# Routing of a mixture of experts taken out of a convolution loop and done in one piece behind it

**Trace summary.** One profiled execution on the slowest core, in us unless ns is written; L12 is line 12 of the kernel. 1 busy time (PEld: TensorE's weight loads), 2 busy tenths in 40 slices (PEclk: granted clock), 3 DMA queues, 4 the chain that ended last, 5 costly groups with the idle time before them and its releaser, 6 DMA issues. The chain is left out here.

```text
span 2202.9 us, 28187 instructions
## 1 busy us (share of the span) xinstructions
PE 1967.4 (89%) x10217; PEld 1469.8 (67%) x10218; DVE 1145.3 (52%) x1717; ACT 782.7 (36%) x1340; POOL 439.7 (20%) x378
## 2 busy tenths in 40 slices
PE   2788888889689999999979989897699999999996
PEld 2333333333478888888857877676589898789875
DVE  4777787776332323233246586766444444444442
ACT  2366666667421212121122332222333233333331
POOL 3112222100000000000017756462210202220211
PEclk7799999999799999999989999898799999999998
DMA  6333233330110100000037977673342424442431
GB/s 188 63 68 64 59 64 75 62 62 2 58 58 0 57 0 17 41 0 19 19 98 197 237 201 196 167 203 122 124 111 103 117 72 130 130 128 72 132 92 20
DMA packets 90756, 199.84 MB, mean 91 GB/s; under 512 B 16632, under 2 KB 26968, under 8 KB 90616
## 3 DMA queue, kind: packets, MB, share of 16 engines
q1 hardware_dynamic: 80072, 176.88, 28.9%
q0 software_dynamic: 8960, 18.89, 4.5%
q10 hardware_dynamic: 1584, 2.36, 0.5%
HBM read 151.14 MB, written 23.33 MB: 79 GB/s over the span
## 5 line engine op out<-in xcount | busy, mean ns | idle before, releaser
L360 ACT ACTIVATE a_weights<-a_score_ps 128x512 f32<-128x512 f32 x468 | 254.1, 595 | 162.3 <-PE a_score_ps L615 153.7
L445 DVE TENSOR_REDUCE a_maxima<-a_ring 128x2 f32<-128x1024 f32 x256 | 300.4, 1219 | 20.1 <-PE a_ring L587 20.1
L1665 PE MATMUL c_y<-c_toeplitz,c_kv_hi 128*128 128x512 f32 (+2 forms) x768 | 223.7, 373 | 3.3 <-ACT c_v_t L1446 1.3
L961 DVE TENSOR_TENSOR f_inter<-f_silu,f_gu_ps 128x512 f32<-128x512 f32 x64 | 44.0, 688 | 320.3 <-ACT f_silu L880 320.3
L2049 DVE TENSOR_TENSOR e_inter<-e_silu,e_unit 128x320 f32<-128x320 f32 (+1 forms) x88 | 50.9, 578 | 270.3 <-PE e_unit L2119 209.8
L880 ACT ACTIVATE f_silu<-f_gu_ps 128x512 f32<-128x512 f32 x64 | 38.3, 598 | 378.6 <-PE f_gu_ps L1003 378.6
L2119 PE MATMUL e_unit<-e_x_hi,e_gu_hi 128*128 (+1 forms) x704 | 158.9, 348 | 11.2 <-issue 8.7
L1665 PEld LDWEIGHTS c_y<-c_toeplitz,c_kv_hi 128*128 128x128 f32 x768 | 142.5, 200 | 37.3 <-issue 10.6
L1499 POOL TENSOR_TENSOR c_kv<-c_v_t,r_raw 128x512 f32<-128x512 f32 x128 | 142.5, 1124 | 121.5 <-PE c_y L1669 115.0
L1971 POOL DMA_INDIRECT out<-e_y,r_add_rows x40 | 62.9, 1573 | 514.1 <-DVE e_y L2066 504.9
L2119 PE MATMUL e_unit<-e_x_hi,e_gu_lo 128*128 (+1 forms) x704 | 158.9, 348 | 0.0
(11 more groups left out here) (270 smaller groups left out, 3686.9 us busy)
## 6 DMA issues: line engine op xcount, KB each, us to landing
r_raw<-in_experts SPq DMA_DIRECT2D x64, 768.0 KB, 4.4
r_raw<-in_ctx_heads SPq DMA_DIRECT2D x128, 256.0 KB, 4.9
c_toeplitz<-k_split SPq DMA_DIRECT2D x32, 512.0 KB, 7.2
f_raw<-in_ffn SPq DMA_DIRECT2D x16, 768.0 KB, 6.6
a_ctx_raw<-in_ctx SPq DMA_DIRECT2D x8, 512.0 KB, 3.3
a_stack0q<-a_qk_hi SPq DMA_DIRECT2D x64, 64.0 KB, 2.3
a_stack1k<-a_qk_hi SPq DMA_DIRECT2D x64, 64.0 KB, 2.3
a_stack1q<-a_qk_hi SPq DMA_DIRECT2D x64, 64.0 KB, 2.3
```

The source lines that it names most:

```text
L360: act.activation(weights[:, step % 2, 2 * u + half, :], score_ps[:, (2 * pair + half) % BANKS, :], ACT.Exp, scale=SCALE).then_inc(exp_done, 1)
L445: dve.tensor_reduce(maxima[:, h // 8, :, h % 8 // 2, tc], unit_banks(("max", m, i)), AX.X, ALU.max).then_inc(taken, 1)
L961: dve.tensor_tensor(inter[:, par, :], silu[:, par, :], gu_ps[:, bank(g, t, m), 1, :], ALU.mult).then_inc(mult_done, 1)
L1665: pe.matmul(y[:, mc * P:T], products[:, h % 2, mc, cols], toeplitz[:, slot, part, 0:T - mc * P], start=(mc == k == 0), stop=False)
```

**Starting point.**

| what | before |
|---|---|
| median of 3 runs | 2208.36 us |
| the profiled execution's own time, its span | 2204.63 us, 2202.9 us |
| mean granted clock of TensorE, share of full speed | 0.939 |
| TensorE busy | 1967.4 us, 89% of the span |
| VectorE busy | 1145.3 us, 52% |
| ScalarE busy | 782.7 us, 36% |
| GpSimd busy | 439.7 us, 20% |
| convolution, first and last weighed product | 1165.43 us, 1529.07 us |
| first expert product | 1571.21 us |

**Reference program.**

```python
x = x + cross_attention(layernorm(x), ctx)           # 16 heads
x = x + w_down(silu(w_gate(x_n)) * w_up(x_n))        # x_n = layernorm(x), hidden 2048
# gated long convolution: channels h (32), heads i, j (8 each)
kv = v[b, h, i, None, :] * x2[b, h, None, j, :]      # v = layernorm(x), x1 = x2 = ctx
y = causal_conv(kv, k[h]) + kv * skip                # length 512
x = x + einsum('bhijl,bhil->bhjl', y, x1)
# mixture of experts: 8 experts, the best 2 of a row
logits = einsum('bsd,de->bse', layernorm(x), gate)
weights, picks = top_k(logits, 2); weights = softmax(weights)
x = x + sum_over_picks(weight * wo[e](silu(w0[e](x_n)) * w1[e](x_n)))
```

**Modification.** The loop no longer routes groups of four tiles. The first 14 tiles are chosen together in the last channel, and counted, placed and marked in the block behind the loop, in which the last two tiles follow as a second part; the table grows in one accumulation. The first expert's rows are gathered in that block, and the first expert's turns on TensorE move behind its branch. At the convolution's entry ScalarE takes the root ahead of the high part of `k`, VectorE builds its 0/1 matrices ahead of the reciprocal, and the three high parts of channel 0 move forward. The last down product of the second stage releases each of its four tiles by itself. Three scratch tiles of the convolution now lie in the tile of gathered rows.

```diff
 # second stage, last down product and its addition
-    mm.then_inc(down_done, 1)
+        if last:
+            mm.then_inc(tile_full, 1)
+    if not last:
+        mm.then_inc(down_done, 1)
 ...
+            if last:
+                dve.wait_ge(tile_full, tb + 1)
 ...
-ROUTE_GROUPS = TILES // GROUP_TILES
+MOST = TILES - 2
+PARTS = (slice(0, MOST), slice(MOST, TILES))
 # convolution, entry
+            ln.rstd_scalar(act)
             act.wait_ge(k_in, 16)
             act.activation(k_hi[:, :], k_raw[:, :], ACT.Copy).then_inc(k_hi_done, 1)
-            ln.rstd_scalar(act)
 ...
+        FIRST_HIGH = (HALF_TILES + 2, HALF_TILES + 3, HALF_TILES + 6)
 ...
-                if n >= TILES - SPLIT:
-                    high(0, n - TILES + SPLIT)
+                if n in FIRST_HIGH:
+                    high(0, FIRST_HIGH.index(n))
 ...
-            ln.rstd_vector(dve, residual)
+            norm_aggregate(dve, ln.stats, ln.meanvar, ln.aggr_done, range(TILES))
+            dve.wait_ge(ln.const_ready, 5)
+            for par in range(2):
+                dve.tensor_reduce(pick[:, par, :, par, :], ln.ident[:, :].rearrange("p (b i j) -> p b j i", b=2, i=NH), AX.X, ALU.add).then_inc(picks_done, 1)
 ...
+            dve.tensor_copy(eights[:, :].rearrange("p (g j) -> p g j", j=NH), of_eight[:, :].unsqueeze(2).broadcast_to([P, P // NH, NH])).then_inc(picks_done, 1)
+            dve.wait_ge(ln.std_done, 1)
+            dve.reciprocal(ln.rstd[:, :], ln.std[:, :]).then_inc(ln.rstd_done, 1)
 # convolution, loop over h, VectorE
-                g = group_at(h, CHOOSE)
-                if g is not None:
-                    router.choose(dve, g, 0)
-                g = group_at(h, PLACE)
-                if g is not None:
-                    router.place(dve, g)
+                if h == H - 1:
+                    router.choose(dve, 0, 0)
                 weigh(h, 2)
 ...
-                    router.choose(dve, g, 1)
 ...
-                    router.weigh(dve, g)
-                    router.carry(dve, g)
-                    router.combine(dve, g)
 ...
-                    router.take_table(dve, g)
+                if h == H - 1:
+                    router.choose(dve, 0, 1)
 ...
-                    router.mark(dve, g, 0)
-                    router.mark(dve, g, 1)
+                if h == H - 1:
+                    router.sum_ahead(dve)
 # convolution, loop over h, TensorE
-                    router.count_tokens(pe, g)
 ...
-                    router.grow_table(pe, g, 0)
-                    router.grow_table(pe, g, 1)
 # block behind the loop, GpSimd
+            pool.wait_ge(rows_ready, 1)
+            routing.gather(pool, xn_rows, 0)
 # block behind the loop, VectorE
+            router.place(dve, 0, router.book)
+            router.take_logits(dve, logits_ps, last)
+            router.choose(dve, 1, 0)
+            router.choose(dve, 1, 1)
+            for k in range(2):
+                mark_tiles(0, k)
+                mark_low(0, k)
+            router.weigh(dve, 0)
+            for k in range(2):
+                hold(0, k, 1, router.share[:, k, PARTS[0]])
+            router.place(dve, 1, rest_ps)
+            router.weigh(dve, 1)
+            for k in range(2):
+                mark_tiles(1, k)
+                hold(1, k, 1, router.share[:, k, PARTS[1]])
+                mark_low(1, k)
 ...
+            router.combine(dve)
 # block behind the loop, TensorE
+            pe.wait_ge(marked, 5)
+            grow(0, 0)
+            pe.wait_ge(marked, 6)
+            grow(0, 1)
+            pe.wait_ge(marked, 12)
+            grow(1, 0)
+            grow(1, 1).then_inc(table_full, 1)
 # experts
-                gather(0)
                 pool.memset(y[:, ST - 1, :], 0.0).then_inc(y_ready, 1)
 ...
-                for k in range(TURNS):
+                    if is_first(e):
+                        for k in range(TURNS):
```

More of the change, by code:

```diff
@@ L933, in _, with add @@
                 split_wd(2, 0)
-                def add(g, t):
-                    dve.wait_ge(down_done, (NB * g + t + 1) * MC)
+                def add(g, t, last=False):
+                    if not last:
+                        dve.wait_ge(down_done, (NB * g + t + 1) * MC)
                     for tb in range(TB):
+                        if last:
+                            dve.wait_ge(tile_full, tb + 1)
                         tile = residual[:, t * TB + tb, :]
@@ L981, in _ @@
                 group(groups - 1, False)
-                add(groups - 1, NB - 1)
+                add(groups - 1, NB - 1, last=not experts)
                 if next_stats is not None:
@@ L1005, in up, with down @@
                     mm.then_inc(up_full, 1)
-                def down(n, m):
+                def down(n, m, last=False):
                     par = m % 2
@@ L1031, in _ @@
                         down(n - (m == 0), (m - 1) % MC)
-                down(groups * NB - 1, MC - 1)
+                down(groups * NB - 1, MC - 1, last=not experts)
 ROWS = P // B
-GROUP_TILES = 4
-ROUTE_GROUPS = TILES // GROUP_TILES
+MOST = TILES - 2
+PARTS = (slice(0, MOST), slice(MOST, TILES))
+PAD = 8
 def mixed_rows(tensor, n):
@@ L1057, in sem @@
             return ctx.enter_context(nc.semaphore("r_" + name))
-        self.ident = routing.ident
+        self.comb, self.ident = routing.comb, routing.ident
         self.eps, self.gate = sb("eps", [P, 1]), sb("gate", [P, TC, EXPERTS])
@@ L1188, in take_logits, with choose @@
         dve.tensor_copy(self.logits[:, n, :], bank[:, 0:EXPERTS]).then_inc(self.logits_out, 1)
[L1190 to L1201, removed]
+    def choose(self, dve, part, k):
+        tiles = PARTS[part]
+        shape = [P, tiles.stop - tiles.start, EXPERTS]
@@ L1213, in choose, with sel @@
             dve.tensor_tensor(self.diff[:, tiles], self.best[:, 1, tiles], self.best[:, 0, tiles], ALU.subtract).then_inc(self.diff_done, 1)
[L1215 to L1222, removed]
+    def sel(self, part):
+        tiles = PARTS[part]
+        return self.chosen[0][:, PAD + 1 + tiles.start:PAD + 1 + tiles.stop, :]
@@ new lines, in sum_ahead, with exponent @@
+    def sum_ahead(self, dve):
+        n = MOST + 1
+        source = self.chosen[0]
+        for step, target in ((1, 1), (2, 2), (4, 1), (8, 2)):
+            target = self.chosen[target]
+            op = dve.tensor_tensor(target[:, PAD:PAD + n, :], source[:, PAD:PAD + n, :], source[:, PAD - step:PAD - step + n, :], ALU.add)
+            if step == 8:
+                op.then_inc(self.chosen_done, 1)
+            else:
+                self.after(dve, op)
+            source = target
+    def exponent(self, act, part):
+        act.wait_ge(self.diff_done, part + 1)
+        act.activation(self.share[:, 1, PARTS[part]], self.diff[:, PARTS[part]], ACT.Exp).then_inc(self.exp_done, 1)
@@ L1223, in weigh @@
+    def weigh(self, dve, part):
+        tiles = PARTS[part]
+        dve.wait_ge(self.exp_done, part + 1)
         self.after(dve, dve.tensor_scalar(self.diff[:, tiles], self.share[:, 1, tiles], 1.0, None, ALU.add))
@@ L1225, in weigh, with combine @@
         self.after(dve, dve.tensor_tensor(self.share[:, 1, tiles], self.share[:, 1, tiles], self.share[:, 0, tiles], ALU.mult))
[L1227 to L1236, removed]
+    def combine(self, dve):
@@ L1242, in combine @@
                                               self.mix[:, 1, :, :].rearrange("p t e -> p e t"), ALU.add))
[L1244 to L1257, removed]
-        mm.then_inc(self.counted, 1)
@@ L1260, in place @@
[L1260 to L1264, removed]
-        for k in range(2):
[L1266 to L1271, removed]
-        self.after(dve, dve.tensor_copy(self.slot_low[:, :, :], self.part_int[:, 1, :, :]))
@@ L1274, in mark @@
-    def mark(self, dve, g, k):
-        tiles = self.tiles(g)
-        if g:
-            dve.wait_ge(self.table_grown, 2 * g - 1 + k)
-        wide = [P, GROUP_TILES, SLOT_TILES]
-        self.after(dve, dve.tensor_tensor(self.hot_tile[:, k, :, :], self.iota[:, 0:SLOT_TILES].unsqueeze(1).broadcast_to(wide),
-                                          self.slot_tile[:, k, :].unsqueeze(2).broadcast_to(wide), ALU.is_equal))
-        for n, held in enumerate((self.token[:, tiles], self.share[:, k, tiles])):
-            dve.tensor_tensor(self.holds[:, k, :, n, :], self.hot_tile[:, k, :, :], held.unsqueeze(2).broadcast_to(wide),
-                              ALU.mult).then_inc(self.hot_done, 1)
-        dve.tensor_tensor(self.hot_low[:, k, :, :], self.iota[:, :].unsqueeze(1).broadcast_to([P, GROUP_TILES, P]),
-                          self.slot_low[:, k, :].unsqueeze(2).broadcast_to([P, GROUP_TILES, P]), ALU.is_equal).then_inc(self.hot_done, 1)
@@ L1288, in grow_table @@
-    def grow_table(self, pe, g, k):
-        pe.wait_ge(self.hot_done, 3 * (2 * g + k + 1))
-        for t in range(GROUP_TILES):
-            mm = pe.matmul(self.book[0:2 * SLOT_TILES, self.TABLE], self.holds[:, k, t, :, :].rearrange("p n s -> p (n s)"), self.hot_low[:, k, t, :],
```

(169 more changed lines are left out.)

110 lines of the change are left out of this document (44 added, 66 removed).

**Forecast.** TensorE was taken to bound the convolution loop. The terms -60.7 (loop), +5 (taken off for the loop), -4 (entry) and +5 (tail) gave about -55 us, so 2153 us, range 2143 to 2171 us.

**Outcome.** The edit saved 2.6% of the run time.

The changed kernel takes 2149.98 us, the median of four runs (2140.49 to 2156.47 us), against 2208.16 us before (2205.73 to 2209.12 us). The ratio is 0.9735, with a 95% interval from 0.9696 to 0.9773. The profiled execution took 2140.49 us with a span of 2138.8 us; it is the fastest of the four, so the two traces lie 64.1 us apart where the medians lie 58.2 us apart.

The account below looks back on a forecast made before the run.

Parts of the forecast that it names:

- The loop at its undisturbed pace: Convolution loop, head 9 to head 31: 22 heads at 19.02 us for two take 209.2 us, not 269.9: -60.7 us.
- What was taken off for the loop: Convolution loop: 4 us of the gain deducted for busy transfers, 1 us for choosing fourteen tiles in the last head.
- The rival: Convolution loop: transfers cannot hold the pace, two heads take 24 us, time about 2209 us; chance of slower 0.03.
- The entry, -4 us: Convolution's entry: additions behind the last down product shrink, some 1.8 us; earlier root and high parts about 2 us.
- The tail, +5 us: Behind the loop: marks end some 6 us later, gathers run before the block ends; first expert product about 5 us later.
- the reserve in the loop: Convolution loop: +5 us in the sum, 4 us for transfers and 1 us for choosing fourteen tiles.

**Why the prediction was right, and where it was not.**

The main cause of the measured 58 us is that VectorE's routing work left the convolution loop. With that work put back alone, and nothing of TensorE's part, the kernel took 2204.53 us, nearly the 2209.3 us of the kernel before beside it, and 22 heads (channels) of the loop took 263.5 us, where the changed kernel takes 209.7 us and the kernel before 269.9 us.

- **The loop at its undisturbed pace: right.** The forecast read 19.02 us for two heads from the part of the loop ahead of the first routed group, 209.2 us for 22 heads, and the changed kernel takes 209.74 us for them where the kernel before took 269.94 us. The 60.2 us split by the rows: TensorE's idle time falls from 26.8 to 0.2 us; its routing products are worth 10.4 us (put back alone they lengthened the heads by that much, at an unchanged pace of the rest); the other 23 us of its busy time are the clock, which stood at a mean of 0.90 and now stands at 1.00. Of the idle time before, 20.7 us were waits of sums for products that VectorE had yet to weigh, and 6.0 us waits of the routing's own products for VectorE's marks. The Trainium skill, TensorE: Matmul & The Clock Gate, section HAM oscillation — how this bites in real kernels, has it that waits for transfers between bursts of products make the next burst run at half rate. The trace agrees, though the wait here is for VectorE: in the kernel before, products of one shape (128x512, the low part) take 0.63 us soon after a wait of 4.55 us, at a granted clock of 0.50, and 0.40 us some 5 us later, at 1.00.
- **What was taken off for the loop: too much.** The forecast took off 4 us for transfers that could not hold the pace and 1 us for choosing fourteen tiles in the last head. The transfers did run at a share of 0.87 and VectorE waited 27.9 us for spread tiles over the loop, but TensorE, which has five banks to run ahead in, waited for none of it: its busy time is 209.80 of 210 us. Both terms together measured 0.5 us over the 22 heads and 0.3 us in the rest of the last head. The rival, a loop held by the transfers at 24 us for two heads, did not come about.
- **The entry, -4 us: right within its spread.** The forecast counted on earlier additions behind the last down product, an earlier root and earlier high parts. Trace against trace they are worth 4.2 us; with these edits four kernels took 64.5 to 68.6 us from the last down product to the fifteenth weighed product, and two without them 70.7 and 71.8 us. With the entry alone as before, the kernel took 2152.33 us, which the times do not tell apart from 2149.98 us.
- **The tail, +5 us: the term that was mis-sized.** It measured +12.6 us. The forecast had the marks end 6 us later, put the growing of the table at nothing, and by its sum took the early gathers for a gain of about 1 us. Counted from the logits, the marks end 5.2 us later, near the forecast. What was missed is, first, the growing of the table: its 64 passes on TensorE took 9.62 us, the first 23 of them at a clock of 0.50 up to the last mark and the others at 0.99, and the table was copied 4.9 us after the last mark, before 2.0 us. Second, the early gathers: the next block begins only after GpSimd has issued all five, and 4.9 us after the last of them, so that 23.3 us instead of 17.3 us pass from the read rows to the first expert product. With the gathers put back into the next block 17.5 us pass and the kernel took 2143.45 us. The read rows themselves come 1.6 us sooner after the table copy than before.

That the sum came out at 2153 us against 2149.98 us is in part luck: the reserve in the loop, 5 us where 0.8 us was needed, made up for part of the 7.6 us missing in the tail, and some microseconds came from elsewhere. The stretch from the last down product to the first expert product accounts for 51.5 of the 64.1 us between the two profiled executions; 9.2 us lie in the experts and 3.5 us ahead of the last down product. The early gathers bring 1.6 us of the 9.2 us: in the four traces with early gathers the first 48 expert products take 11.13 to 11.16 us, in the two without them 12.73 and 13.02 us. In the four experiments the experts take 624.6 to 627.1 us from their first product to the end, between the 631.7 us of the trace before and the 622.5 us after. What more of this the change causes, and what is one execution against another, stays open.

**What to carry to other kernels.**

A stretch of the loop that does not yet carry the extra work gives the price of that work directly: pace there, times the count, against the time elsewhere. Small instructions on an in-order engine that feeds TensorE are paid twice here, in TensorE's wait (26.6 us) and in the low clock that follows it (23 us); done in one piece behind the loop, the routing gave back 12.6 us. An early start of transfers on a queue whose engine must still reach the end of a block can delay everything behind that end: here it put the first expert product 5.8 us later.

**What the runs showed that was not expected.**

The routing's small instructions were long only in the loop. A two-input product of 128x32 (the shares times the choice) took 1.10 us there on the mean and 0.20 us in the tail of the kernel before, where GpSimd stood idle; an operation with a scalar on 128x4 took 1.04 us there and 0.17 us in the tail; a reduction of 128x32 took 0.19 us in both, and so did, within 0.01 us, a product of 128x32 that reads one operand from PSUM. GpSimd was busy for about 150 us of the 22 heads, with instructions of 1.12 and 1.38 us on the mean. In the trace before, 53 of 114 routing instructions in these heads took at least 0.15 us longer than the same line in the tail, 45 us longer together. Each of the 53 began while a GpSimd instruction ran, and 43 of them ended within 0.07 us behind the end of one; reductions that began beside one kept their 0.19 us. The Trainium skill, GPSIMD Engine Reference, section 1 Specifications, states that GpSimd shares its SBUF interfaces with VectorE and contends with VectorE's instructions that have two SBUF inputs or run in a 2-port mode; the rows agree for two inputs, with 1.10 us against 0.18 us for the product with an operand in PSUM. So some 45 us of the VectorE work that the change took out of the loop go with waits beside GpSimd. No run here took GpSimd's work away from the loop while the routing stayed in it, so how much of the 60 us this is was not tried.

After the last early gather was issued at 1500.35 us, the next block began at 1505.23 us, 4.9 us later, where the block behind VectorE's last instruction followed after 1.1 us before and after 1.4 us with the gathers put back. The trace shows what the end of the block waited for: GpSimd's drain at that end lasted until 1504.14 us, 0.56 us behind the last packet of the gathers, which landed at 1503.58 us. In the three other traces with early gathers it also ended 0.56 to 0.57 us behind their last packet, while its distance from the last issue varied from 3.38 to 3.79 us over the four. With the gathers in the next block the drain took 0.05 us.
